# Constant under the norms' root as a third set of moments, a shorter first quantisation, 7 pairs of fillers, and a new order

### What does this kernel compute?

```python
x = x + autocorrelation_attention(layer_norm(x), context)       # spectra, 9 strongest delays
y = layer_norm(x)
for l in range(2):
    # 8 heads, rotary, l2-normalised q and k, local causal mask
    y = attention(shift_tokens(y)) + y
    h = layer_norm(shift_tokens(y)) * gain + offset
    y = (w_up(h) * gelu(w_gate(h))) @ w2 + y
x = x + y                                                       # residual stream of the stack
z = layer_norm(x)
x = x - context_to_token(z) + gated(cross_attention(z, context))
y = layer_norm(x)
s = 127 / clip(max(abs(y)), 1e-5)                               # a step for each token
yd = round(y * s) / s
h = silu(conv3(yd, ternary(w1)) + conv_b)
x = x + quantised(h) @ ternary(w2)
```

### What does the change do?

The variance comes out of bn_aggr with 1e-5 in it: a set of moments with count 0, mean 0 and 1e-5 * 128 as its sum of squares is placed behind the real sets. Then no addition stands between bn_aggr and POOL's power. In the first quantisation the reciprocal is taken of the largest magnitude before the root is there, the multiplication by 127 is done by ACT on the centred tokens, and the division by 127 moves into ACT's copy of the turned tokens. The largest magnitude is found before the root arrives as before. 7 pairs of fillers are left of 20, the order is new, and some of the steps that may run on either of two engines change sides. In the second layer the shift of tokens on PE waits for y1 by a signal of its own, which DVE now makes before its other addition.

```diff
--- before.py
+++ after.py
@@ -190,21 +190,20 @@
 
 
 ORDER = """
-    warm.0 warm.1 exp.0 warm.2 sst warm.3 warm.4 warm.5 sxn sct stx sb spk spq warm.6 wvo warm.7 sco tables vhat wt
-    warm.8 small coef warm.9 mask.0.0 agg.0 warm.10 vo.0 norm.0 agg.1 yT.0.0 magnitudes warm.11 pk.0.0 norm.1 pv.0.0.0
-    yT.0.1 ss.0.0.1 pq.0.0 pv.0.0.1 rot.0.0.1 add.0.0.1 rot.0.0.0 pk.0.1 pq.0.1 tq.0.0 ss.0.0.0 tk.0.0 kn.0.0 ss.0.1.1
-    rot.0.1.1 rot.0.1.0 vo.1 add.0.1.1 scores.0.0 pv.0.1.1 sm.0.0.0 ss.0.1.0 kn.0.1 tq.0.1 sm.0.0.1 pv.0.1.0 mask.0.1
-    nm.0.0.0 tk.0.1 vg nm.0.0.1 scores.0.1 pT.0.0.0 mask.1.1 sm.0.1.0 sm.0.1.1 pT.0.0.1 nm.0.1.0 wo.0.0 pT.0.1.0
-    nm.0.1.1 hm.0.0 qs hs.0.0 rounding warm.12 pT.0.1.1 xn.0.0 wo.0.1 hm.0.1 gelu.0 hT.0.0 hs.0.1 taps gu.0.0.2 xn.0.1
-    gu.0.0.0 gu.0.0.1 qw gelu.1 hT.0.1 parts yT.1.0 gu.0.1.0 gu.0.1.1 ss.1.0.1 pk.1.0 gu.0.1.2 rot.1.0.1 pq.1.0
-    rot.1.0.0 yT.1.1 pv.1.0.1 pk.1.1 mask.1.0 tq.1.0 add.1.0.1 kn.1.0 ss.1.1.1 rot.1.1.1 add.1.1.1 pv.1.1.1 kn.1.1
-    pq.1.1 ss.1.0.0 rot.1.1.0 tk.1.0 exp.1 pv.1.0.0 scores.1.0 tk.1.1 sm.1.0.0 sm.1.0.1 tq.1.1 pv.1.1.0 nm.1.0.0
-    ss.1.1.0 down.0.0 scores.1.1 nm.1.0.1 pT.1.0.0 sm.1.1.0 pT.1.0.1 tap.2 sm.1.1.1 ldr nm.1.1.0 wo.1.0 nm.1.1.1 hm.1.0
-    vs pT.1.1.0 hs.1.0 down.0.1 tap.1 pT.1.1.1 xn.1.0 wo.1.1 hT.1.0 tap.0 hs.1.1 hm.1.1 gu.1.0.0 xn.1.1 gu.1.0.1
-    gu.1.0.2 ks hT.1.1 vr down.1.0 z_moments.0 gu.1.1.0 gu.1.1.1 gu.1.1.2 kw zn.0 down.1.1 z_moments.1 zT.0 hb.0.1 s1.0
-    s2.0 vc.0 zn.1 warm.13 p1.0 zT.1 p2.0 p1T.0 s1.1 a.0 p1.1 s2.1 p2.1 mix.0 hb.0.0 hb.1.1 p1T.1 vc.1 a.1 quant.0
-    warm.14 warm.15 mix.1 quant.1 dT.0 warm.16 am.0.0 hb.1.0 h.0.1 h.0.0 dT.1 am.0.1 hq.0.0 warm.17 am.1.0 silu h.1.0
-    am.1.1 hq.0.1 hq.1.0 h.1.1 warm.18 hqT.0.1 warm.19 hqT.0.0 hq.1.1 hqT.1.0 hqT.1.1 ffn.0 ffn.1
+    stx sct sst sxn sb small spk gelu.0 spq wvo sco tables vhat wt warm.0 coef warm.1 agg.0 agg.1 warm.2 norm.0
+    magnitudes norm.1 vo.1 ss.0.0.1 yT.0.0 add.0.0.1 mask.0.0 pk.0.0 yT.0.1 pq.0.0 rot.0.0.1 rot.0.0.0 vo.0 pq.0.1
+    pk.0.1 kn.0.0 rot.0.1.0 ss.0.1.1 pv.0.0.0 tq.0.0 tk.0.0 ss.0.0.0 tq.0.1 scores.0.0 pv.0.1.0 mask.0.1 rot.0.1.1
+    add.0.1.1 sm.0.0.0 kn.0.1 sm.0.0.1 ss.0.1.0 pv.0.1.1 tk.0.1 pv.0.0.1 scores.0.1 nm.0.0.0 nm.0.0.1 pT.0.0.0 sm.0.1.0
+    sm.0.1.1 ks qs pT.0.0.1 nm.0.1.0 wo.0.0 nm.0.1.1 hm.0.0 pT.0.1.0 hs.0.0 rounding xn.0.0 mask.1.0 pT.0.1.1 wo.0.1
+    hm.0.1 taps hT.0.0 hs.0.1 xn.0.1 gu.0.0.0 gu.0.0.1 gu.0.0.2 parts hT.0.1 yT.1.0 gu.0.1.2 gelu.1 gu.0.1.0 pk.1.0
+    gu.0.1.1 ss.1.0.1 pq.1.0 add.1.0.1 kn.1.0 ss.1.0.0 yT.1.1 rot.1.0.1 rot.1.0.0 vg pq.1.1 down.0.0 pk.1.1 tq.1.0
+    tk.1.0 rot.1.1.0 tq.1.1 scores.1.0 mask.1.1 ss.1.1.1 rot.1.1.1 add.1.1.1 exp.1 sm.1.0.0 kn.1.1 down.0.1 sm.1.0.1
+    nm.1.0.0 pv.1.0.1 tk.1.1 ss.1.1.0 pv.1.1.1 pv.1.0.0 scores.1.1 nm.1.0.1 pT.1.0.0 sm.1.1.0 sm.1.1.1 pT.1.0.1 nm.1.1.0
+    nm.1.1.1 pv.1.1.0 wo.1.0 pT.1.1.0 vs tap.2 hs.1.0 pT.1.1.1 hm.1.0 ldr silu xn.1.0 wo.1.1 hm.1.1 hT.1.0 hs.1.1 xn.1.1
+    gu.1.0.0 gu.1.0.1 gu.1.0.2 kw hT.1.1 vr down.1.0 z_moments.0 gu.1.1.1 gu.1.1.0 tap.0 gu.1.1.2 tap.1 exp.0 zn.0
+    hb.1.1 down.1.1 z_moments.1 zT.0 qw s1.0 hb.0.0 zn.1 s2.0 p1.0 zT.1 p2.0 vc.0 p1T.0 s1.1 a.0 s2.1 p1.1 p2.1 mix.0
+    p1T.1 vc.1 a.1 c127.0 warm.3 quant.0 warm.4 mix.1 dT.0 quant.1 hb.0.1 c127.1 am.0.0 am.0.1 hb.1.0 h.0.1 h.0.0 dT.1
+    h.1.0 am.1.0 hq.0.1 hq.0.0 am.1.1 h.1.1 hq.1.0 warm.5 warm.6 hqT.0.1 hqT.0.0 hq.1.1 hqT.1.0 hqT.1.1 ffn.0 ffn.1
 """
 
 
@@ -219,8 +218,8 @@
 EITHER = ("nm", "pT", "pv", "tk", "tq", "vo", "add", "sm", "hqT", "hq", "kn")
 
 ON_VECTOR = {tuple([word.split(".")[0], *map(int, word.split(".")[1:])]) for word in """
-    add.1.1.1 hq.0.0 hq.1.0 hqT.0.0 hqT.0.1 hqT.1.1 kn.0.0 kn.0.1 nm.0.1.0 nm.1.0.1 nm.1.1.0 nm.1.1.1 pT.0.0.1 pT.1.0.1
-    sm.0.0.0 tk.0.1 tq.1.1
+    add.0.1.1 add.1.1.1 hq.1.0 hq.1.1 hqT.1.1 kn.1.1 nm.0.0.0 nm.0.1.0 nm.1.0.1 nm.1.1.0 pT.0.0.1 pT.1.0.1 pT.1.1.0
+    sm.0.0.0 sm.0.1.0 tk.0.1 tk.1.1 vo.1
 """.split()}
 
 
@@ -424,10 +423,10 @@
         x0 = sb("x0", [128, NB, 128])
         ctx_all = sb("ctx_all", [S, NB, 128])
         ctxT = sb("ctxT", [128, NB, S])
-        stats = sb("stats", [128, NB, 6])
-        half_stats = sb("half_stats", [128, NB, 2, 6])
+
+        stats = sb("stats", [128, NB, 9])
+        half_stats = sb("half_stats", [128, NB, 15])
         meanvar = sb("meanvar", [128, NB, 2])
-        vareps = sb("vareps", [128, NB])
         rstd = sb("rstd", [128, NB])
         search_xn = sb("search_xn", [128, NB, 128])
         spec_t = sb("spec_t", [128, 2, NB, 128])
@@ -485,7 +484,7 @@
         cmax = sb("cmax", [128, 2, NB])
         csum = sb("csum", [128, 2, NB])
         cinv = sb("cinv", [128, 2, NB])
-        centred = sb("centred", [128, NB, 128])
+        centred, centred_127 = (sb(name, [128, NB, 128]) for name in ("centred", "centred_127"))
         yq, yd = (sb(name, [128, NB, 128]) for name in ("yq", "yd"))
         amax = sb("amax", [128, 4, NB])
         ydT = sb("ydT", [128, NB, T + 2])
@@ -522,6 +521,7 @@
 
         warm_set = sem("warm_up_operand_set")
         rows_cleared = sem("rows_for_one_row_products_cleared")
+        empty_sets_placed = sem("moments_of_empty_sets_placed")
         pool_set = sem("pool_constants_set")
         conv_loaded = sem("conv_bias_loaded")
         conv_ready = sem("conv_bias_parts_ready")
@@ -566,6 +566,9 @@
         cmax_ready = Signal(sem("cross_max_ready"), told("s1", "s2"))
         cprob_ready = Signal(sem("cross_prob_ready"), told("p1", "p2"))
         absmax_ready = Signal(sem("largest_magnitude_ready"), keys_of("mix"))
+        subtracted_ready = Signal(sem("mean_subtracted"), keys_of("mix"))
+        centred_ready = Signal(sem("centred_times_127_ready"), keys_of("mix"))
+        y1_ready = Signal(sem("attended_tokens_ready"), [(b,) for l, b in keys_of("wo") if l == LAYERS - 1])
         yd_ready = Signal(sem("quantised_input_ready"), keys_of("quant"))
         first_half_ready = Signal(sem("first_half_step_ready"), [(b,) for b, x in keys_of("am") if x == 0])
         hidden_step_ready = Signal(sem("hidden_step_ready"), [(b,) for b, x in keys_of("am") if x == 1])
@@ -663,13 +666,13 @@
 
             def search_deviations():
                 pool.wait_ge(svar_ready, 1)
-                pool.tensor_tensor(rstd[:, :], vareps[:, :], minus_half[:, 0:NB], ALU.pow).then_inc(srstd_ready, 1)
+                pool.tensor_tensor(rstd[:, :], meanvar[:, :, 1], minus_half[:, 0:NB], ALU.pow).then_inc(srstd_ready, 1)
 
             def deviations(name):
                 def deviation(*key):
                     a, b = CHUNKS[key[0]] if name in ("z_moments", "mix") else (key[-1], key[-1] + 1)
                     pool.wait_ge(*var_ready.after(name, *key))
-                    pool.tensor_tensor(rstd[:, a:b], vareps[:, a:b], minus_half[:, 0:b - a], ALU.pow).then_inc(rstd_ready.sem, 1)
+                    pool.tensor_tensor(rstd[:, a:b], meanvar[:, a:b, 1], minus_half[:, 0:b - a], ALU.pow).then_inc(rstd_ready.sem, 1)
                 return deviation
 
             def inverse_norms(l, b, part):
@@ -727,15 +730,12 @@
             def moments(src, batches):
 
                 for b in batches:
-                    last = dve.bn_stats(stats[:, b, :], src(b))
+                    last = dve.bn_stats(stats[:, b, 0:6], src(b))
                 last.then_inc(dsteps.sem, 1)
                 dve.wait_ge(*dsteps.next())
                 for b in batches:
                     last = dve.bn_aggr(meanvar[:, b, :], stats[:, b, :])
-                last.then_inc(dsteps.sem, 1)
-                dve.wait_ge(*dsteps.next())
-                a, b = batches[0], batches[-1] + 1
-                return dve.tensor_scalar(vareps[:, a:b], meanvar[:, a:b, 1], LN_EPS, None, ALU.add)
+                return last
 
             def normalise(src, dst, batches):
                 for b in batches:
@@ -945,20 +945,21 @@
                 dve.wait_ge(*banks.full("wo", l, b))
                 u = banks.of("wo", l, b)[:, 0:128]
                 if l == LAYERS - 1:
+                    dve.wait_ge(*banks.taken("down", l - 1, b))
+                    dve.tensor_tensor(unshifted(l, b), u, y0[:, b, :], ALU.add).then_inc(y1_ready.sem, 1)
                     dve.wait_ge(*xs_ready.after(b))
-                    dve.tensor_tensor(xs[:, b, :], u, xs[:, b, :], ALU.add)
+                    dve.tensor_tensor(xs[:, b, :], u, xs[:, b, :], ALU.add).then_inc(*banks.frees("wo", l, b))
+                    return
                 dve.tensor_tensor(unshifted(l, b), u, y0[:, b, :], ALU.add).then_inc(*banks.frees("wo", l, b))
 
             def shifted_moments(l, b):
 
                 dve.wait_ge(*banks.taken("wo", l, b))
-                dve.bn_stats(half_stats[:, b, 0, :], y1[:, l, b, 0:DHALF])
+                dve.bn_stats(half_stats[:, b, 0:6], y1[:, l, b, 0:DHALF])
                 dve.wait_ge(*banks.full("hs", l, b))
```

(45 more changed lines are left out.)

### Where does the old version spend its time?

One profiled execution on the slowest core, in us unless ns is written; L12 is line 12 of the kernel. 1 busy time (PEld: TensorE's weight loads), 2 busy tenths in 40 slices (PEclk: granted clock), 3 DMA queues, 4 the chain that ended last, 5 costly groups with the idle time before them and its releaser, 6 DMA issues.

```text
span 105.7 us, 2015 instructions; the slowest of 8 cores (105.0 to 105.7 us)
## 1 busy us (share of the span) xinstructions
PE 95.8 (91%) x624; PEld 67.6 (64%) x624; DVE 80.0 (76%) x272; ACT 60.0 (57%) x171; POOL 38.2 (36%) x55
## 2 busy tenths in 40 slices
PE   6999999899999999889999998599579989999980
PEld 2386467545774687677636576499468868766740
DVE  3326877699999596899979979997857756887481
ACT  0520120577669997856565999395376674353440
POOL 5320000328988807020298839504822200220000
PEclk9999999999999999999999999999999999999999
DMA  2989999994000000000000000000000000000001
GB/s 57 139 229 316 338 259 298 311 342 188 0 0 0 9 0 0 0 0 0 0 6 0 0 3 3 0 0 6 0 0 1 0 0 9 0 0 0 0 3 50
DMA packets 2828, 6.78 MB, mean 64 GB/s; under 512 B 353, under 2 KB 1661, under 8 KB 2561
## 3 DMA queue, kind: packets, MB, share of 16 engines
q1 hardware_dynamic: 2076, 5.78, 18.4%
q10 hardware_dynamic: 741, 0.87, 3.3%
HBM read 6.52 MB, written 0.13 MB: 63 GB/s over the span
## 4 chain that ended last, share of the span: by engine, by line
PE 45%; DVE 29%; ACT 17%; issue 5%; POOL 1%; DVEq 0%; ACTq 0%
ACT prob L1208 10%; PE bank L1762 5%; PE bank L1353 4%; PE bank L1354 4%; DVE ssq L891 3%; PE bank L1568 3%; DVE t_cos L904 3%; DVE t_sin L905 2%; PE bank L1559 2%; DVE xn L967 2%; PE bank L1497 2%; PE bank L1537 2%; DVE gel L974 2%; PE bank L1611 2%; PE bank L1602 1%
## 5 line engine op out<-in xcount | busy, mean ns | idle before, releaser
L672 POOL TENSOR_TENSOR rstd<-vareps,minus_half 128x1 f32<-128x1 f32 x10 | 5.9, 589 | 38.5 <-DVE vareps L738 29.4
L678 POOL TENSOR_TENSOR rnorm<-ssqc,minus_half 128x8 f32<-128x8 f32 x8 | 13.9, 1739 | 9.4 <-DVE ssqc L893 9.2
L1208 ACT ACTIVATE prob<-bank,nmax,rnorm 128x128 f32<-128x128 f32 x32 | 14.2, 463 | 1.7 <-DVE nmax L934 1.7
L1353 PE MATMUL bank<-zeros 128*128 128x512 bf16 x20 | 9.1, 455 | 1.0 <-DVE zeros L1142 1.0
L1578 PE MATMUL bank<-vx,probT 128*128 128x128 f32 x64 | 8.6, 282 | 1.1 <-DVE probT L1006 1.1
L1354 PE MATMUL bank<-zeros 128*128 128x512 bf16 x20 | 9.1, 455 | 0.0
L1578 PEld LDWEIGHTS bank<-vx,probT 128*128 128x128 f32 x64 | 7.7, 191 | 1.7 <-issue 1.3
L1497 PE MATMUL bank<-wqk_weights,yT 128*128 128x512 f32 x16 | 8.2, 606 | 0.3 <-ACT yT L1178 0.3
L1568 PE MATMUL bank<-head_wvo,yT 128*128 128x512 f32 x16 | 8.3, 599 | 0.0
L1602 PE MATMUL bank<-hT,w_weights 128*128 128x128 f32 (+1 forms) x48 | 6.4, 280 | 0.5 <-ACT hT L1223 0.5
L696 POOL TENSOR_TENSOR prob<-prob,rinv 128x256 f32<-128x256 f32 x8 | 4.8, 611 | 5.6 <-DVE rinv L942 5.6
(11 more groups left out here) (281 smaller groups left out, 237.4 us busy)
## 6 DMA issues: line engine op xcount, KB each, us to landing
wqk_weights<-weights_in SPq DMA_DIRECT2D x1, 1536.0 KB, 18.0
wvT_weights<-weights_in SPq DMA_DIRECT2D x1, 1024.0 KB, 11.5
tap_w<-rows_in SPq DMA_DIRECT2D x1, 768.0 KB, 12.3
w_weights<-weights_in SPq DMA_DIRECT2D x1, 682.0 KB, 15.0
wqk_weights<-weights_in SPq DMA_DIRECT2D x1, 512.0 KB, 9.3
q<-weights_in SPq DMA_DIRECT2D x2, 256.0 KB, 11.6
cst<-constants_in ACTq DMA_DIRECT2D x1, 320.0 KB, 8.5
cst<-constants_in ACTq DMA_DIRECT2D x1, 256.5 KB, 6.9
```

The lines of the kernel that those rows point to most:

```text
L678: pool.tensor_tensor(rnorm[:, b, heads], ssqc[:, b, heads, 0], minus_half[:, :], ALU.pow).then_inc(rnorm_ready.sem, 1)
L1208: last = act.activation(prob[:, b, s, h, :], banks.of("sim", l, b, s)[:, h * 128:h * 128 + 128], ACT.Exp, bias=nmax[:, b, n:n + 1], scale= ...
L1353: pe.matmul(u[:, :], zeros[:, :], zeros[:, :].unsqueeze(1).to_broadcast([128, 4, 128]), start=True, stop=True).then_inc(*banks.fills("warm ...
```

### How fast was the old version?

| | before |
|---|---|
| time, median of 3 | 107.64 us (107.58 to 107.99) |
| profiled execution | 107.45 us, span 105.7 us |
| PE, DVE, ACT, POOL busy | 95.8, 80.0, 60.0, 38.2 us |
| chain that ended last, by engine | PE 45%, DVE 29%, ACT 17%, issue 5% |
| fillers (L1353, L1354) | 20 pairs, 18.2 us of PE |
| granted clock of TensorE, by slice | 9 tenths or more in all 40 |
| ACT_TABLE_LOAD | 6, of 1.28 us each, at 3.27, 42.64, 58.87, 76.07, 83.27 and 93.40 us; those at 76.07 and 83.27 are in the chain |

### What was predicted before the run?

The prediction took a chain over two batches, with PE, DVE and ACT taking turns, as the bound; 1.7 us cost minus 2.9 gained gave -1.2 us, less a little for new waits: 106.7 us, range 105.0 to 108.9.

### Faster or slower?

New time over old: 0.9861, so faster.

The changed kernel takes 106.44 us (median of 4 runs, 106.15 to 106.51) beside 107.62 us (107.58 to 107.99) for the kernel before: a ratio of 0.9861, with a 95% interval of 0.9818 to 0.9904, or 1.2 us less. The profiled execution took 106.51 us, its span is 104.7 us.

What follows compares the result with a forecast made beforehand.

Steps and rivals of the forecast that it cites:

- cold start: Start of the chain on PE: without fillers the first real products run at half rate; net cost about 1.7 us.
- the second collision: Second layer: half of xn, 1.40 us beside GpSimd's two tap products, should return to near 0.3; gain about 0.7 us.
- fillers in the way: Start, on PE: removing fillers that stood before the correlations and the coefficients gives back 0.6 us.
- The feared other side: Gaps keep PE at half rate up to the first projections, 17 to 20 us: cost 4 us, time about 109.0 us.
- Silu's table serving Gelu: Between hT and the first gate: an earlier Silu loads, while ACT idles, a table serving Gelu too; gain about 0.7 us.
- The constant under the root: Three or four norms on the path lose the addition of the constant, 0.23 us with its gap; gain 0.8 us.
- the shorter quantisation: First quantisation loses two dependent steps, as ACT scales by 127 beside the root; gain 0.5 us.
- The order in the middle: New order in the middle may lose some of the gain to new waits; a little taken off the sum.
- The earlier Exp load: Loading the Exp table earlier gives perhaps 0.2 us.

### Why the prediction came true in the sum, and where its steps were wrong

The forecast was 106.7 us, a cost of 1.7 us at the start and gains of 2.9 behind it. Measured: 106.44 us, a cost of 2.76 up to the summed product of the spectra and gains of 4.04 from there to the last result on DVE, a stretch that is called the rest here. Direction and size of the sum were right; most terms were not, and the largest one was missing. The cost was 1.06 us too low and the gains 1.14 too low. That these two errors cancel is luck.

**The main cause** of the 1.2 us: the new order keeps GpSimd's three products of tap weights away from the DVE operations that they slowed most, and with other moves it takes 3.1 us off the rest, more than the cold start costs. In the kernel before a product of 1.27 us stood beside a DVE operation on 128x4 values, which took 1.25 us instead of 0.16, and ACT's exponentials came after an idle time of 1.66 us; two more stood beside a half of a norm that took 1.40 us instead of 0.30. With these products cut to one column the kernel before fell from 108.07 to 106.48 us and its rest by 2.07; the changed kernel took 106.38 us instead of 106.44, and its rest fell by 0.29. The prediction saw the second collision, and priced it at 0.7 us. With two of the products put back there in the changed kernel, the stretch up to the end of that norm took 0.68 us more, but the whole rest only 0.43, since in the new order these products slow the norm ahead of the cross-attention instead (0.72 us for 0.33). The prediction missed the first collision, which was in the trace as well. The Trainium skill, page "SBUF — State Buffer", section "SBUF: two separate sides", says that GpSimd and VectorE share one pair of ports as an exclusive lock, taken by a VectorE operation with two SBUF inputs or in a two-port mode, and that the loser blocks for the whole of the other's instruction. The traces agree with the blocking: the operation on 128x4 values ended when the product on GpSimd did (66.35 + 1.27 = 67.62 and 66.38 + 1.25 = 67.63), the half norm about when the first of its two products did (75.05 and 75.00), and both read SBUF only. The half norm was the one that waited although its recorded start is 0.08 us ahead of the product's.

**The cold start** was priced at 1.7 us net (2.0 to 2.5 less 0.6 for fillers in the way). With 13 pairs taken out of the old order, nothing else changed, the product of the spectra came 2.11 us later and the rest was 0.34 us shorter, 1.77 together, and the kernel was 1.24 us slower (110.18 beside 108.94). So this term was sized well, though the fillers in the way gave 0.34 and not 0.6: those ahead of the correlations are gone, but a pair still stands ahead of the coefficients. What the sum left out is the head of the new order: it adds 0.65 us (2.76 - 2.11). Nearly all of it is the context's transform, which now stands behind the tokens' transform and not ahead of it: the bias rows' product starts at 8.17 us, mean of the cores, where in the old order with 7 pairs it starts at 7.58. DVE also waits there for a load of constants, but in the changed kernel that costs nothing: on every core its product of the two spectra starts 0.11 us behind PE's last product. The feared other side, half rate up to the first projections, did not come: in the changed kernel the products from 12.34 us on run at full rate.

**Silu's table serving Gelu** (0.7 us) failed outright. The changed kernel loads both, 1.28 us each, at 73.89 and 76.09 us. And with a true Gelu load in place of the Silu the kernel took 106.55 us, no gain. So in the new order the load does not limit: DVE does the other batch's norm in the meantime. Moving that norm back behind the gate that waits for the load cost 0.6 us of rest (107.21 us). What a Gelu load alone would have given in the old order, where DVE stood idle for 1.15 us until the gelu came, was not run. The Trainium skill, page "ScalarE: Activation LUTs", section "Table sets: the hidden batching unit", names Gelu as the anchor of a set of its own and puts tanh with exp; the trace agrees with both, since Gelu was loaded after Silu, and the tanh of the gate came after exp without a load. Its about 2.7 us for a switch are not seen here: the load takes 1.28 us, and the gelu starts 0.01 us behind its end (76.09 + 1.28 = 77.37, and 77.38).

**The constant under the root** (0.8 us) and **the shorter quantisation** (0.5 us): with the new operations alone in the old order the rest fell by 0.64 us, where the two were priced at 1.3. Stage by stage: 0.22 in the first layer up to the first xn, 0.18 in the second, 0.40 in the quantisation, and 0.19 given back behind it. In that last stretch ACT's scaling of batch 1 now comes before the Silu load (1.28 us) and the turned tokens' copy of batch 1 comes later; this is read from the timeline. The 0.40 holds a norm without its addition as well as the shorter quantisation, and no run parts the two. The constant won nothing at the second layer's norm of batch 1, which stands behind a gate, and nothing at the norms ahead of the cross-attention, where DVE is still busy with gates and with the maximum of the scores.

**The order in the middle**, of which the prediction expected a small loss, gave 3.06 us of rest. 1.8 are the taps' place and 0.6 the norm ahead of the gate, if the two add up. About 0.7 us were not isolated. In the stretch that holds both collisions the changed kernel won 1.30 us, less than the place of the taps alone is worth, so other moves lose time there; between the first xn of layer 1 and the first score maximum of layer 2 it won 0.82, of which no run took a part back.

**The earlier Exp load** (0.2 us): in the changed kernel the first exponential starts 0.03 us after its maximum (83.72 and 83.45 + 0.24), where it had come 0.47 us after it. But from the start of the norm ahead of the cross-attention to that exponential the two kernels differ by 0.06 us only (2.35 and 2.41), since the tap products lengthen this norm by 0.39. With the tap products cut to one column in the changed kernel it is 2.18 us, 0.23 less than in the kernel before.

### What carries over to other kernels?

Look in the trace for VectorE operations that take many times what others of their shape take, and for the GpSimd instruction beside them: moving that one in the list can be worth more than removing operations. Before a wait is put down to a table load, ask what the waiting engine could have done in the meantime. Fillers at the start did not help where the first chain had another wait: with six pairs put back ahead of the changed kernel's first product, PE then stood idle for up to 3.04 us behind a late load, and seven of eight cores lost half of the granted clock for a time.

### What did the runs show of the hardware that was not expected?

- In the changed kernel with six pairs of fillers ahead of its first product, an idle stretch of 3.04 us on PE, ahead of the correlations, was followed by a granted clock of 0.60 and 0.55 in the next two stretches of 6 us, with PE busy all the time. On six other cores idle stretches of 1.61 to 2.83 us were followed by a lower granted clock too, and on the last one, after 1.39 us, it stayed at 1.00. The Trainium skill, page "TensorE: Matmul & The Clock Gate", section "What's actually happening", names two rates, 1.2 and 2.4 GHz; the trace agrees, with fillers of 0.63 us in these stretches and of 0.38 on the core that kept its clock.
- The last wait for the store differs by program: 1.2 to 1.4 us in some, 2.1 to 3.0 us in the two with the new operations in the old order, though the store is the same. The cause stays open.
- Eight cores with the same program differ by up to 0.9 us in when the summed product of the spectra is ready. Behind it they differ by nearly nothing, unless one waits for a load. A kernel that starts late has slack against late loads: this may be part of why the changed kernel's four times lie within 0.4 us, and those of the kernel before, beside the experiments, mostly between 107.5 and 109.0; that was not tested by itself.
